# A graph convolution with residual and layer norm: fp32 projection in place of an fp32r split, with a new order of work

## What was changed

The split of x and of the weights into a high and a low part goes: x transposed is copied once as fp32, and each graph is projected by one fp32 matmul of 256 columns. The shift goes, except where ScalarE normalises: GpSimd and VectorE use mean and rstd directly, and VectorE normalises one graph of four in most groups. TensorE's order becomes: projection of a group, transposes of the group after the next, aggregation of the group before. In the prologue the bias of the first two groups is copied to PSUM by VectorE and ScalarE instead of being multiplied in; the bias is loaded by the sync queue and the first x by ScalarE's; six fp32r matmuls of 512 columns take the place of sixteen transposes as warm-up. In the last groups ScalarE takes part of the normalisation.

```diff
@@ -27,13 +26,12 @@
 AHEAD = 8
 MASKS = 4
 VALS = 3
-WARM_UP = 16
-FILLED = 2
+WARM_UP = 6
 STEEP = 1024.0
 
-NORM_POOL = {LAST - 1: (), LAST: ()}
-NORM_ACT = {LAST - 1: (0, 1, 2, 3), LAST: ()}
-NORM_DVE = {LAST: (0, 1, 2, 3)}
+NORM_POOL = {LAST - 2: (0, 1), LAST - 1: (), LAST: ()}
+NORM_ACT = {LAST - 2: (2, 3), LAST - 1: (0, 1, 2, 3)}
+NORM_DVE = {LAST - 2: (), LAST - 1: (), LAST: (0, 1, 2, 3)}
 
 
 def gnn_resnorm_kernel(nc, x, adj, w_fwd, w_bwd, w_loop, wg_fwd, wg_bwd, wg_loop,
...
@@ -196,13 +191,13 @@
             return sum_ps[g % 2][:, span(graphs), :]
 
         def norm_pool(g):
-            return NORM_POOL.get(g, (0, 1, 2, 3))
+            return NORM_POOL.get(g, (0, 1, 2))
 
         def norm_act(g):
             return NORM_ACT.get(g, ())
 
         def norm_dve(g):
-            return NORM_DVE.get(g, ())
+            return NORM_DVE.get(g, (3,))
 
         def through(of, g):
...
@@ -217,6 +212,8 @@
         @block.sync
         def _(sp):
             sp.dma_start(w_nat[:, 0, :], w_loop).then_inc(w_in, 16)
+            sp.dma_start(bias_f[:, 0, :], b_loop.partition_broadcast(128)).then_inc(bias_in, 16)
+            sp.dma_start(bias_f[:, 1, :], bg_loop.partition_broadcast(128)).then_inc(bias_in, 16)
 
             def load_x(g):
                 sp.dma_start(rows[:, g, :, :], x_g[g]).then_inc(x_in[g], 16)
@@ -227,7 +224,6 @@
             def store(g, graphs):
                 sp.dma_start(out_g[g, :, span(graphs), :], rows[:, g, span(graphs), :]).then_inc(stored, 16)
 
-            load_x(0)
             for g in range(1, AHEAD):
                 load_x(g)
                 load_adj(g - 1)
@@ -267,21 +263,13 @@
 
         @block.gpsimd
         def _(pool):
+            pool.memset(ones[:, :].bitcast(F32), 1.0).then_inc(ones_ready, 1)
             pool.memset(ident[:, :], 0.0).then_inc(ident_cleared, 1)
-            pool.memset(shares[:, :].bitcast(F32), 1.0 / HALF).then_inc(const_ready, 1)
-            pool.memset(minus_half[:, :], -0.5).then_inc(const_ready, 1)
+            pool.memset(minus_half[:, :], -0.5).then_inc(half_ready, 1)
             pool.wait_ge(ident_cleared, 1)
             pool.affine_select(out=ident[:, :], in_=ident[:, :], compare_op=ALU.not_equal, fill=1.0,
                                base=0, pattern=[[-1, 128]], channel_multiplier=1).then_inc(ident_ready, 1)
-
-
-            pool.wait_ge(bias_in, 32)
-            pool.tensor_scalar(bias_rows[:, 0, :], bias_f[:, :, :].rearrange("p a d -> p (a d)"),
-                               1.0, 0.0, ALU.mult, ALU.add).then_inc(bias_step, 1)
-            pool.wait_ge(bias_step, 1)
-            pool.tensor_tensor(bias_rows[HALF:128, 0, :], bias_f[HALF:128, :, :].rearrange("p a d -> p (a d)"),
-                               bias_rows[HALF:128, 0, :].bitcast(F32), ALU.subtract).then_inc(bias_step, 1)
-            pool.wait_ge(const_ready, 2)
+            pool.wait_ge(half_ready, 1)
 
             def make_rstd(g):
                 for i, graphs in enumerate(parts(g)):
@@ -291,16 +279,15 @@
 
             def normalise(g):
                 if norm_pool(g):
-                    pool.wait_ge(shift_ready, g + 1)
+                    pool.wait_ge(rstd_ready, upto(g))
                     for b in norm_pool(g):
-                        ts = pool.tensor_scalar(rows[:, g, b, :], rows[:, g, b, :], rstd[:, g, b:b + 1],
-                                                shift[:, g, b:b + 1], ALU.mult, ALU.add)
+                        ts = pool.tensor_scalar(rows[:, g, b, :], rows[:, g, b, :], stats[:, g, b, 1:2],
+                                                rstd[:, g, b:b + 1], ALU.subtract, ALU.mult)
                     ts.then_inc(o_pool, 1)
 
             for g in range(GROUPS):
-                if g >= 1:
-                    normalise(g - 1)
                 make_rstd(g)
+                normalise(g)
 
             wait_all_stored(pool)
             pool.wait_ge(general_ready, 1)
@@ -319,41 +306,28 @@
 
         @block.tensor
         def _(pe):
-            def keep_busy(n):
-                for _ in range(n):
-                    pe.transpose(hg_ps[0][:, 0, 0, :], ident[:, :], ident[:, :])
+            def touch_banks(n):
+
+                for i in range(n):
+                    mm = pe.matmul(hg_ps[i // 2 % 2][:, i % 2 * 2:i % 2 * 2 + 2, :, :].rearrange("p b a d -> p (b a) d"),
+                                   ones[:, :], ones[:, :].unsqueeze(1).broadcast_to([128, 4, 128]),
+                                   start=True, stop=True)
+                mm.then_inc(banks_touched, 1)
 
             def transpose_x(g):
                 pe.wait_ge(x_in[g], 16)
                 if g >= 2:
 
-                    pe.wait_ge(lo_ready, g - 1)
+                    pe.wait_ge(xT_ready, g - 1)
                 for b in range(GB):
                     t = pe.transpose(xT_ps[g % 2][:, b * N:(b + 1) * N], rows[:, g, b, :], ident[:, :])
                 t.then_inc(xT_done, 1)
 
-            def add_bias(g, start):
-                for b in range(0, GB, 2):
-                    mm = pe.matmul(hg_ps[g % 2][:, b:b + 2, :, :].rearrange("p b a d -> p b (a d)"), shares[:, :],
-                                   bias_rows[:, :, :].broadcast_to([128, 2, 2 * D]), start=start, stop=True,
-                                   skip_group_check=True)
-                return mm
-
-            def project_hi(g, graphs, clear=False):
-                for b in graphs:
-                    for i, w in enumerate((wcat_hi, wcat_lo)):
-                        pe.matmul(hg_ps[g % 2][:, b, :, :], xT_hi[:, g % 2, b * N:(b + 1) * N], w[:, :, :],
-                                  start=clear and b % 2 == 0 and i == 0, stop=True, skip_group_check=True)
-
-            def project_lo(g, graphs):
-                for b in graphs:
-                    mm = pe.matmul(hg_ps[g % 2][:, b, :, :], xT_lo[:, g % 2, b * N:(b + 1) * N], wcat_hi[:, :, :],
+            def project(g, i):
+                for b in parts(g)[i]:
+                    mm = pe.matmul(hg_ps[g % 2][:, b, :, :], xT[:, g % 2, b * N:(b + 1) * N], w_loop_cat[:, :, :],
                                    start=False, stop=True, skip_group_check=True)
-                return mm
-
-            def project(g, graphs):
-                project_hi(g, graphs)
-                return project_lo(g, graphs)
+                mm.then_inc(hg_done, 1)
 
             def aggregate(g):
                 pe.wait_ge(mask_ready, g + 1)
...
             pe.wait_ge(ident_ready, 1)
-            keep_busy(WARM_UP)
             pe.wait_ge(wg_in, 16)
             pe.transpose(sum_ps[1][:, 0, :], wg_nat[:, 0, :], ident[:, :]).then_inc(wgT_done, 1)
             pe.wait_ge(w_in, 16)
             pe.transpose(sum_ps[0][:, 0, :], w_nat[:, 0, :], ident[:, :]).then_inc(wT_done, 1)
             pe.wait_ge(wgT_copied, 1)
-            pe.matmul(hg_ps[1][:, 0, 0, :], w_nat[:, 0, :], wgT[:, 0, :], start=True, stop=True)\
+            pe.matmul(xT_ps[1][:, 0:128], w_nat[:, 0, :], wgT[:, 0, :], start=True, stop=True)\
                 .then_inc(wprod_done, 1)
             transpose_x(0)
-
-
-            pe.wait_ge(wlo_ready, 2)
-            pe.wait_ge(hi_ready, 1)
-            project_hi(0, range(GB), clear=True)
-            pe.wait_ge(lo_ready, 1)
-            project_lo(0, range(GB))
-            pe.wait_ge(bias_step, 2)
-            add_bias(0, start=False).then_inc(hg_done, 1)
+            pe.wait_ge(wcat_ready, 2)
             transpose_x(1)
 
-            for s in range(2, GROUPS + 2):
-                p = s - 1
-                if p < GROUPS:
-                    if p >= 2:
-
-                        pe.wait_ge(vals_ready, upto(p - 2))
-                    if p < FILLED:
-                        add_bias(p, start=True)
-                    else:
-
-                        pe.wait_ge(bias_filled, p - FILLED + 1)
-                    pe.wait_ge(hi_ready, p + 1)
-                    project_hi(p, range(0, 2))
-                    pe.wait_ge(lo_ready, p + 1)
-                    mm = project_lo(p, range(0, 2))
-                    if p == LAST:
-                        mm.then_inc(hg_done, 1)
-                if s < GROUPS:
-                    transpose_x(s)
-                if p < LAST:
-                    project(p, range(2, 3))
-                aggregate(s - 2)
-                if p < LAST:
-                    project(p, range(3, 4)).then_inc(hg_done, 1)
-                if p == LAST:
-                    project(p, range(2, 4)).then_inc(hg_done, 1)
+            for g in range(GROUPS):
+                pe.wait_ge(xT_ready, g + 1)
+
+                if g == 0:
+                    pe.wait_ge(first_filled, 2)
+                else:
+                    pe.wait_ge(bias_filled, g)
+                project(g, 0)
+                if g + 2 < GROUPS:
+                    transpose_x(g + 2)
+                if g >= 1:
+                    aggregate(g - 1)
+            project(LAST, 1)
+            aggregate(LAST)
 
             pe.wait_ge(row_max_ready, 1)
```

(123 more changed lines are left out.)

## The computation

```python
h = x @ W_loop.T
g = h @ Wg_loop.T
vals = (h + b_loop) * sigmoid(g + bg_loop)
y = x + relu(swapaxes(adj == 1, -1, -2) @ vals)     # one loop relation, per graph
out = (y - mean(y)) / sqrt(var(y) + 1e-5)           # over the 128 features
```

## The kernel as it stood

| | before |
|---|---|
| time, median of 3 runs | 69.8 us (69.78 to 70.54) |
| the profiled execution | 70.34 us, span 68.6 us |
| TensorE matmul, weight load busy | 55.7 us, 50.7 us |
| VectorE, ScalarE, GpSimd busy | 50.4, 44.7, 43.0 us |
| chain that ended last | TensorE 72%, VectorE 12%, the rest ScalarE, GpSimd and issue |

### Its profile

The page is one execution under the profiler, slowest core; times in us unless marked ns, Lnnn a source line. Parts: engine busy times, 40 slices in busy tenths (PEclk is TensorE's granted clock), DMA queues, the critical chain, the costliest instruction groups (busy, mean ns, idle before and its releaser), DMA issues.

```text
span 68.6 us, 1324 instructions
## 1 busy us (share of the span) xinstructions
PE 55.7 (81%) x409; PEld 50.7 (74%) x409; DVE 50.4 (74%) x124; ACT 44.7 (65%) x87; POOL 43.0 (63%) x83
## 2 busy tenths in 40 slices
PE   1998598999999999999999999999999959532100
PEld 1995495989899999898989889898989849320000
DVE  0003503389999999899998999998999985799520
ACT  0712437698988898979797797979796880206200
POOL 5000600000898989879798989898797989895300
PEclk9999999999999999999999999999999999995555
DMA  0659999999306997989877999989324150505190
GB/s 0 182 143 276 307 290 291 284 296 276 102 0 179 272 245 231 281 234 271 251 192 223 260 299 275 264 245 275 103 64 137 25 153 0 153 2 151 53 253 0
DMA packets 25942, 12.92 MB, mean 189 GB/s; under 512 B 848, under 2 KB 25936, under 8 KB 25936
## 3 DMA queue, kind: packets, MB, share of 16 engines
q1 hardware_dynamic: 25232, 12.52, 67.0%
q10 hardware_dynamic: 704, 0.33, 1.7%
HBM read 8.65 MB, written 4.19 MB: 187 GB/s over the span
## 4 chain that ended last, share of the span: by engine, by line
PE 72%; DVE 12%; issue 4%; ACT 4%; POOL 4%; DVEq 0%; ACTq 0%; POOLq 0%
PE hg_ps L345 22%; PE sum_ps L365 22%; PE hg_ps L350 10%; PE xT_ps L332 10%; PE hg_ps L324 5%; DVE stats L570 3%; DVE vals L557 3%; POOL rstd L289 3%; DVE rows L563 2%; ACT gate L480 2%; ACT xT_hi L473 2%; PE hg_ps L376 1%; DVE var_eps L577 1%; DVE rows L592 1%; PE hg_ps L337 1%
## 5 line engine op out<-in xcount | busy, mean ns | idle before, releaser
L296 POOL TENSOR_SCALAR rows<-rows,rstd,shift 128x128 f32<-128x128 f32 x56 | 24.5, 453 | 4.2 <-DVE shift L583 4.2
L289 POOL TENSOR_TENSOR rstd<-var_eps,minus_half 128x4 f32<-128x4 f32 (+1 forms) x17 | 16.6, 974 | 10.3 <-DVE var_eps L577 9.4
L345 PE MATMUL hg_ps<-wcat_hi,xT_hi 128*128 128x256 f32 x64 | 20.2, 328 | 1.1 <-ACT xT_hi L473 1.0
L365 PE MATMUL sum_ps<-vals,mask 128*128 128x128 f32 x124 | 17.4, 282 | 2.8 <-DVE vals L557 1.8
L365 PEld LDWEIGHTS sum_ps<-vals,mask 128*128 128x128 f32 x124 | 15.1, 191 | 4.8 <-ACT mask L488 3.5
L345 PE MATMUL hg_ps<-wcat_lo,xT_hi 128*128 128x256 f32 x64 | 17.2, 281 | 0.0
L350 PE MATMUL hg_ps<-wcat_hi,xT_lo 128*128 128x256 f32 x64 | 15.0, 282 | 0.0
L480 ACT ACTIVATE gate<-hg_ps 128x512 f32<-128x512 f32 (+1 forms) x17 | 9.7, 573 | 7.3 <-PE hg_ps L350 7.1
L504 ACT ACTIVATE hg_ps<-bias_f 128x1024 f32<-128x1024 f32 x14 | 14.4, 1026 | 0.0
L549 DVE TENSOR_TENSOR xT_lo<-xT_ps,xT_hi 128x512 fp32r<-128x512 f32 x16 | 11.0, 685 | 4.5 <-ACT xT_hi L473 4.5
L345 PEld LDWEIGHTS hg_ps<-wcat_hi,xT_hi 128*128 128x128 f32 x64 | 12.1, 190 | 2.5 <-DVE wcat_lo L542 1.0
(11 more groups left out here) (38 smaller groups left out, 24.4 us busy)
## 6 DMA issues: line engine op xcount, KB each, us to landing
rows<-in_x SPq DMA_DIRECT2D x16, 256.0 KB, 5.1
adj_sb<-in_adj SPq DMA_DIRECT2D x16, 256.0 KB, 4.7
out<-rows SPq DMA_DIRECT2D x15, 256.0 KB, 2.8
out<-rows ACTq DMA_DIRECT2D x1, 128.0 KB, 2.1
out<-rows SPq DMA_DIRECT2D x1, 128.0 KB, 2.4
w_nat<-in_L_gnn_W_loop SPq DMA_DIRECT2D x1, 64.0 KB, 2.0
wg_nat<-in_L_gnn_Wg_loop ACTq DMA_DIRECT2D x1, 64.0 KB, 2.1
bias_f<-in_L_gnn_b_loop ACTq DMA_DIRECT2D x1, 64.0 KB, 4.5
```

What stands on the lines that cost most here:

```text
L289: pool.tensor_tensor(rstd[:, g, span(graphs)], var_eps[:, g, span(graphs)], minus_half[:, span(graphs)], ALU.pow).then_inc(rstd_ready, 1)
L296: ts = pool.tensor_scalar(rows[:, g, b, :], rows[:, g, b, :], rstd[:, g, b:b + 1], shift[:, g, b:b + 1], ALU.mult, ALU.add)
L345: pe.matmul(hg_ps[g % 2][:, b, :, :], xT_hi[:, g % 2, b * N:(b + 1) * N], w[:, :, :], start=clear and b % 2 == 0 and i == 0, stop=True, sk ...
L365: mm = pe.matmul(sums_of(g, graphs)[:, b - graphs[0], :], mask[:, g % MASKS, b, :], vals[:, g % VALS, b, :], start=True, stop=True)
```

## Expected

TensorE was to bound the loop: third group's projection at about 13.7 us, thirteen periods of 3.15 us to 54.65, 3.9 us to the last product, 7.9 us behind it; span 66.5, time 67.6 us, range 65.0 to 69.6.

## Measured

Slower: a run takes 5.4% more time than it did.

The changed kernel took 73.9 us, median of 4 runs (73.66 to 74.21), against 70.07 us for the kernel before (69.78 to 70.54): a ratio of 1.054, with a 95% interval of 1.046 to 1.062. The profiled execution took 74.21 us with a span of 72.4 us.

A forecast was written before the change was run, and what follows sets the result against it.

The forecast's parts named there:

- the sum: Loop, per group: TensorE needs 3.09 us, VectorE and ScalarE near 2.7 us each; period 3.15 us, against 3.13 before.
- TensorE's price of the fp32 projection: Loop: columns set the pace, so fp32 costs 0.22 us an instruction, 0.44 us a matmul, 1.76 us a group.
- the ends: Prologue and end: third group's projection at about 13.7 us; last product 3.9 us after the last group's projection, not 5.8.
- from span to time: Whole kernel: span 66.5 us against 68.6 us before, turned into a time of 67.6 us.
- The rival that I named: Whole kernel: TensorE's lower clock in the first groups (+1.5 us) and period 3.3 us (+2) give 71 us; slower 0.09.
- The opposite way out: Loop: weight loads set the 0.11 us, projection halves, period nears 2.75 us, time 62.5 us; no chance of its own.

## Afterwards

### Why the prediction was wrong

The forecast was 67.6 us, faster; the kernel took 73.9 us, slower. The main cause: in the changed kernel GpSimd normalises by subtracting the mean and multiplying by rstd, and that instruction costs 0.80 us (median) where multiply-add cost 0.45 us. Three of them and the rstd make 3.54 us a group with no wait between, against the 3.06 us that TensorE needs, and GpSimd became the engine that sets the end, with 67% of the chain. With the shift put back, so that GpSimd multiplies and adds, and all else of the change kept, the kernel took 68.86 us, about 1.2 us less than the kernel before. The form alone, put into the kernel before, took it from 70.0 to 89.4 us. With only the subtract exchanged for an add (so the mean is added, with the work otherwise the same), the instruction fell from 796 to 451 ns, and the time was 68.0 us.

- **The step that failed: GpSimd was not in the sum.** The forecast costed TensorE in full, gave VectorE and ScalarE 2.7 us a group, and named no time for GpSimd, although the diff rewrites its inner instruction. GpSimd was a likely place: it was busy 43.0 of 68.6 us before. Had I taken the old 453 ns for the new form, the sum would have been 1.03 + 3 x 0.45 = 2.4 us and looked safe; the error would have stood all the same. No row of the kernel before holds a GpSimd subtract-multiply, so its price was unknown, not equal.
- **Why 41 x 0.35 us did not cost 14 us.** With multiply-add GpSimd has slack in every period of 3.06 us. The dearer form first fills that slack; only the rest, about 0.47 us a group, lengthens GpSimd's period. Against the kernel with the shift put back the span grows by 72.4 - 67.0 = 5.4 us. About 1.4 us of it shows in the loop, where VectorE waits for rstd (up to 1.1 us a group): from the third group's projection to the last group's it is 40.75 us against 39.33. Most, 3.6 us, comes at the end, where GpSimd's backlog is worked off: from there to the last product it is 8.46 us against 4.89.
- **Right: TensorE's price of the fp32 projection.** I expected 0.22 us an instruction from the columns, and 3.09 us of TensorE a group. With the shift put back, a projection's eight instructions start 1.73 us before the transposes behind them, 0.216 us each, and the period where TensorE sets it was 3.06 us, a little under the 3.15 forecast. The Trainium skill, page FP8 and Floating Point Precision, section TensorE Precision Notes, says that true fp32 goes through the array in four passes; the trace agrees, with 2 x 0.216 us for a matmul of 256 columns against 0.11 to 0.12 us for one fp32r matmul. One fp32 matmul is thus dearer than the three fp32r ones that it replaces (0.43 against about 0.35 us); the loop breaks even only because the gaps go. Before, the period of 3.13 us held about 0.4 us beyond 1.4 us of projection, 0.44 of transposes and 0.89 of aggregation; now it holds none.
- **Half right: the ends.** The third group's projection was forecast at 13.7 us and came at 14.35 (before it had come at 14.64, not at the 14.4 that the forecast took from its rows). Group 0's projection took 2.88 us, little over half the pace of the later ones (1.60). In one run, with GpSimd multiplying and adding on the same operands (which leaves the mean in), it took 1.59 us and the third group began at 13.04. So, by the pace, the low clock of the first group, which the forecast kept for its rival, cost about 1.3 us in the measured kernel too. At the end, with the shift put back, the last product came 4.9 us after the last group's projection began (53.78 to 58.67), not 3.9; the kernel before needed 5.8. That it came at 58.67, where the forecast's sum has 54.65 + 3.9 = 58.55, is luck: the projection began 0.9 us earlier and the end took 1.0 us longer than forecast.
- **A slip in the sum: from span to time.** The forecast made 67.6 us of a span of 66.5. In the runs the time exceeds the span by 1.7 to 1.8 us (70.34 less 68.6 before, 74.21 less 72.4 after), so its own span stands for about 68.2 us. The 2.1 us saved were taken off the median of 69.8, while the span of 68.6 belongs to the execution of 70.34.
- **The rival that I named was the wrong one.** It had a low clock in the first groups (+1.5 us) and TensorE's period at 3.3 us (+2), together 71 us. The slow start came; the dearer period did not: TensorE's was 3.06 us wherever it set the pace. A third engine passed it. The opposite way out, a projection at half the price (62.5 us), falls with the 0.216 us an instruction.

Another explanation would be that GpSimd is held up by VectorE's own tensor-scalar instruction, which the change puts beside it. The Trainium skill, page SBUF — State Buffer, section Who interferes with whom, says that VectorE in some modes locks a port that GpSimd shares, and the later one waits. This case's runs do not bear it out as the cause. In the kernel before, where VectorE normalises none of the graphs in the loop, the subtract form took 787 to 799 ns, and in the changed kernel the 26 of GpSimd's 41 instructions that overlap none of VectorE's took 790 to 802 ns. A small effect of that kind is there:

```profile
35.28 0.35 DVE L544 TENSOR_SCALAR rows<-rows,stats,rstd 128x128 f32<-128x128 f32 x1 [0.44 <-POOL rstd L277]
...
35.35 0.86 POOL L284 TENSOR_SCALAR rows<-rows,stats,rstd 128x128 f32<-128x128 f32 x1
```

From the fourth group to the thirteenth, VectorE's instruction and the first of GpSimd's three run side by side, and that one takes 864 to 887 ns, some 0.07 us more than the other two. With the shift put back the first of three takes 475 to 514 ns where it overlaps VectorE's, against 445 to 452 for the rest. So the pair of engines costs up to 0.07 us a group, the subtract three times 0.35. The run with add in place of subtract is no test of this, since 39 of its 41 instructions overlap none of VectorE's. What inside GpSimd makes a subtract dearer than an add was not tried and stays open.

### What to carry to other kernels

When a diff changes the operation pair of an instruction, treat its price as unknown until a row shows that pair on that engine; and make the per-group sum for every engine, those off the critical path too, since the slack of the second slowest is all that stands between it and the end. A step that looks like overhead (here a 0.15 us shift on VectorE) may be what lets another engine use its cheap form. On GpSimd add and multiply were cheap in either order, so a mean kept with its sign turned would be the natural thing to try; that was not run.

### What the runs showed of the hardware

On GpSimd a tensor-scalar of 128x128 fp32 took 448 to 453 ns (medians) as multiply-add, in three kernels and on two pairs of operands; 451 ns as add-multiply, in one run; and 793 to 796 ns as subtract-multiply, in two kernels on one pair of operands (the mean and rstd). The Trainium skill, page GPSIMD Engine Reference, section 3.1, describes GpSimd's elementwise work as a software loop whose cost depends on its body; a price that differs between two operations of one form fits that, but no run here shows the loop.

On VectorE the same subtract-multiply took about 0.30 us an instruction at the end of both kernels (two in 0.60 us before, and in the changed kernel):

```profile
67.23 0.59 DVE L544 TENSOR_SCALAR rows<-rows,stats,rstd 128x128 f32<-128x128 f32 x2
```

That whole instruction is shorter than the 0.35 us that the subtract adds on GpSimd, so the price is GpSimd's and not the form's everywhere. Other pairs were not timed on VectorE.

In the changed kernel's prologue the profile prints a granted clock of 1.00 while the first projection is slow: its instructions start 0.427 us apart at first, against 0.216 us later. In the run with add in place of subtract it gives 0.50, the 1.2 GHz level, for the same stretch, and there too they start 0.427 us apart. The difference lies in the record: the changed kernel's trace holds no clock record before 10.46 us, just where the pace rises, and the 1.00 printed before that is not a measurement. That the clock was at its lower level there is read from the equal pace. In these traces the pace of equal instructions is the safer sign before the first clock record.
